# One Perceiver layer on one core: paired value blocks in cross attention, and routed experts in three split terms

**Profiler page.** How to read it: one execution, slowest core, us unless ns; L and a number is a source line. 1 busy time by engine, 2 the same in 40 slices (tenths; PEclk the granted TensorE clock), 3 DMA queues, 4 the chain that set the end, 5 groups by cost and what they waited for, 6 DMA issues and landing times. The chain is left out here.

```text
span 3029.8 us, 44905 instructions
## 1 busy us (share of the span) xinstructions
PE 2971.4 (98%) x15813; PEld 1762.5 (58%) x15813; DVE 1830.8 (60%) x1606; ACT 1361.5 (45%) x1888; POOL 48.2 (2%) x43
## 2 busy tenths in 40 slices
PE   8999999999899999999999999999999999999998
PEld 4888888888433333333333333355544888888886
DVE  4544444444799999999999999764664111111111
ACT  3121211211698888888898888443610111111110
POOL 0000000000000000000000000000001000000000
PEclk9999999999999999999999999999999999999999
DMA  5555555556555545454555455302051888787884
GB/s 203 183 186 189 193 188 178 189 194 191 140 129 126 131 116 133 113 133 116 123 124 126 123 126 122 100 15 70 1 212 52 303 311 309 300 310 305 305 306 173
DMA packets 230454, 518.59 MB, mean 171 GB/s; under 512 B 18114, under 2 KB 84290, under 8 KB 200764
## 3 DMA queue, kind: packets, MB, share of 16 engines
q1 hardware_dynamic: 226764, 508.79, 52.3%
q0 software_dynamic: 3584, 8.39, 1.2%
HBM read 403.66 MB, written 113.44 MB: 171 GB/s over the span
## 5 line engine op out<-in xcount | busy, mean ns | idle before, releaser
L845 DVE TENSOR_TENSOR AC<-AC,PR 128x2048 f32<-128x2048 f32 x496 | 1093.7, 2285 | 6.7 <-ACT PR L808 6.7
L808 ACT ACTIVATE PR<-PS 128x1024 f32<-128x1024 f32 x1024 | 994.0, 1023 | 144.5 <-DVE AC L845 98.3
L713 PE MATMUL PS<-QS,KS 128*128 128x512 f32 x2048 | 645.0, 436 | 18.9 <-ACTq L817 9.2
L713 PEld LDWEIGHTS PS<-QS,KS 128*128 128x128 f32 x2048 | 320.9, 189 | 549.9 <-ACT PR L808 518.8
L760 PE MATMUL PS<-PR,VC 128*32 128x512 f32 x4096 | 547.3, 606 | 1.0 <-ACT PR L808 1.0
L1694 ACT ACTIVATE SE<-PS,GB 128x128 f32<-128x128 f32 x256 | 73.1, 368 | 642.1 <-PE PS L1651 642.0
L369 ACT ACTIVATE KH<-PS,bk_s 128x512 fp32r<-128x512 f32 x128 | 88.1, 688 | 561.3 <-PE PS L420 561.3
L276 DVE SCALAR_TENSOR_TENSOR KL<-PS,bk_s,KH 128x512 fp32r<-128x512 f32 x128 | 95.7, 751 | 269.0 <-ACT KH L369 269.0
L1651 PEld LDWEIGHTS PS<-XE,EW 128*128 128x128 f32 x2048 | 233.2, 192 | 12.0 <-issue 12.0
L1651 PEld LDWEIGHTS PS<-AT,EW 128*128 128x128 f32 x2048 | 232.9, 192 | 12.5 <-issue 12.5
L1651 PE MATMUL PS<-AT,EW 128*128 128x128 f32 x2048 | 233.8, 275 | 1.7 <-DVEq L1733 1.7
(11 more groups left out here) (169 smaller groups left out, 2174.6 us busy)
## 6 DMA issues: line engine op xcount, KB each, us to landing
KS<-kh_d SPq DMA_DIRECT2D x256, 256.0 KB
EW<-in_up_w SPq DMA_DIRECT2D x64, 1024.0 KB, 4.8
EW<-in_gw SPq DMA_DIRECT2D x64, 1024.0 KB, 6.9
EW<-in_down_w SPq DMA_DIRECT2D x64, 1024.0 KB, 9.0
AT<-in_ctx SPq DMA_DIRECT2D x32, 1024.0 KB, 5.7
kh_d<-KH SPq DMA_DIRECT2D x32, 1024.0 KB, 4.4
kl_d<-KL SPq DMA_DIRECT2D x32, 1024.0 KB, 6.5
v_d<-VS SPq DMA_DIRECT2D x128, 256.0 KB, 3.0
```

The costliest lines, as they stand in the source:

```text
L713: m = pe.matmul(PS[:, 2 * slot + jj, :], KS[s][:, j, t * P:(t + 1) * P], QS[x_][:, j, :], start=True, stop=True)
L808: nc.scalar.activation(PR[t][:, 2 * hp:2 * hp + 2], PS[:, 2 * slot:2 * slot + 2, :], ACT.Exp, scale=SCALE).then_inc(s_exp, 1)
L845: v.tensor_tensor(a[:], a[:], PR[t][:], ALU.add).then_inc(s_acc, 1)
```

**Starting point.**

| what | value |
|---|---|
| time, median of 3 | 3031.3 us |
| the profiled execution: its own time, its span | 3031.67 us, 3029.8 us |
| granted TensorE clock, mean | 0.994 |
| busy: PE / DVE / ACT | 2971.4 / 1830.8 / 1361.5 us |
| stretch 660 to 1950 us: PE / DVE / ACT busy | 1268.86 / 1198.01 / 1020.10 us |
| stretch 2330 to 3030 us: PE / DVE / ACT busy | 688.11 / 106.69 / 73.10 us |
| data moved in the stretch 2330 to 3030 us | 288 GB/s |

**Computes.**

```python
# cross attention: 16 heads of width 32, 512 queries on 8192 context rows, per batch
q, k, v = ln(x) @ Wq.T + bq, ctx @ Wk.T + bk, ctx @ Wv.T + bv
x = x + softmax(q @ k.T / sqrt(32)) @ v @ Wo.T + bo
# windowed self attention, window 7, with a latent map of keys and values
x = x + window_attention(ln(x))
# 16 experts; each takes the 128 tokens that score highest for it
h = ln(x); s = sigmoid(h @ gate_w.T); score, ids = top_k(s.T, 128)
xin = h[ids]                                      # (16, 128, 512)
up = xin @ up_w.T + up_b; g = xin @ gw.T + gb     # (16, 128, 2048)
eo = (silu(g) * up) @ down_w.T + down_b           # (16, 128, 512)
x = x + scatter_add(eo * score, ids) + shared_ffn(h)
```

**Change tried.** In attention the values of two tiles are taken together after eight scores; scores go one by one through a ring of seven PSUM banks (a pair of banks that are not neighbours gets two exponentials in place of one), `PR` has ten buffers, VectorE adds 59 of 64 tiles (the first two of each accumulator in one add), and five tiles per group are summed by TensorE with a matmul with ones. The loops are written out. In the experts each weight tile is split on the chip in a high fp32r part (a copy on ScalarE) and the rest (a subtraction on VectorE); tokens and hidden values are split too, they stand still in TensorE, and the weights move, 512 columns at a time, three matmuls for each product. Biases come in by a matmul, and the hidden values are transposed on TensorE. Six raw tiles and five split pairs are kept. The loops of the experts are written out too.

```diff
 @@ cross attention, tables
-        SLOTS, PAIRS = 3, NCH // 2
-        OUTB, SUMB = 2 * SLOTS, 2 * SLOTS + 1
+        LEAD, OUTB = 7, 7
+        RING, BUFS, KEPT = 7, 10, list(range(GT - 5, GT))
+        ADDED = [q for q in range(GT) if q not in KEPT]
+        def bank_tables():
+            ring = deque((k, None, 0) for k in range(RING))
+            banks, sums = [], []
+            for m in range(NM):
+                g, v = divmod(m, J * GT)
+                if g and v == LEAD + BATCH:
+                    sums.append(ring.popleft())
+                if g and v == LEAD + BATCH + 2 * (RING - 1):
+                    ring.appendleft((sums[-1][0], "reciprocal", g))
+                banks.append(ring.popleft())
+                ring.append((banks[-1][0], "exp", m // 2 + 1))
 ...
-            PR = [sb(f"PR{i}", [P, J, SQ]) for i in range(KT)]
+            PR = [sb(f"PR{i}", [P, J, SQ]) for i in range(BUFS)]
 @@ cross attention, TensorE
+                def column_sums(bank, src, start=False, stop=False):
+                    for j in range(J):
+                        m = pe.matmul(PS[j * DH:(j + 1) * DH, bank, :], ones[:], src[:, j, :], start=start, stop=stop)
+                    return m
+                def denominator(bg):
+                    bank = take(*SUMS[bg])
+                    for q in KEPT:
+                        column_sums(bank, PR[(bg * GT + q) % BUFS], start=q == KEPT[0])
+                    pe.wait_ge(s_acc, (bg + 1) * MARKS)
+                    column_sums(bank, AC[bg % 2][0])
+                    column_sums(bank, AC[bg % 2][1], stop=True).then_inc(s_l, 1)
+                for m in range(LEAD):
+                    score(m)
+                for p in range(BG * GT // 2):
+                    bg, q = divmod(2 * p, GT)
+                    for m in range(p * BATCH + LEAD, min((p + 1) * BATCH + LEAD, NM)):
+                        score(m)
+                    pe.wait_ge(s_exp, 4 * p + 4)
+                    values(2 * p)
+                    values(2 * p + 1)
+                    if bg and q == 0:
+                        denominator(bg - 1)
 @@ cross attention, ScalarE
+                    if second == first + 1:
+                        nc.scalar.activation(PR[tile % BUFS][:, 2 * hp:2 * hp + 2], PS[:, first:first + 2, :], ACT.Exp,
+                                             scale=SCALE).then_inc(s_exp, 1)
+                    else:
+                        nc.scalar.activation(PR[tile % BUFS][:, 2 * hp], PS[:, first, :], ACT.Exp, scale=SCALE)
+                        nc.scalar.activation(PR[tile % BUFS][:, 2 * hp + 1], PS[:, second, :], ACT.Exp,
+                                             scale=SCALE).then_inc(s_exp, 1)
 @@ cross attention, VectorE
+                        if i in (1, 3):
+                            dve.wait_ge(s_exp, 2 * tile + 2)
+                            v.tensor_tensor(a[i // 2][:], PR[(tile - 1) % BUFS][:], p[:], ALU.add).then_inc(s_acc, 1)
+                        elif i >= 4:
+                            dve.wait_ge(s_exp, 2 * tile + 2)
+                            dve.wait_ge(s_acc, bg * MARKS + i - 3)
+                            v.tensor_tensor(a[i % 2][:], a[i % 2][:], p[:], ALU.add).then_inc(s_acc, 1)
 @@ experts, weights
+        RAWS, PAIRS = 6, 5
+        def load_raw(sp, n):
+            kind, S = TILES[n]
+            if n >= RAWS:
+                sp.wait_ge(s_lo, n - RAWS + 1)
+            src = {"g": gw, "u": up_w, "d": down_w}[kind]
+            sp.dma_start(RAW[:, n % RAWS], src[S // FC, S % FC]).then_inc(s_raw[n % RAWS], 16)
+        def weights_hi(act, n):
+            act.wait_ge(s_raw[n % RAWS], 16 * (n // RAWS + 1))
+            if n >= PAIRS:
+                act.wait_ge(s_used, n - PAIRS + 1)
+            nc.scalar.activation(WH[n % PAIRS][:], RAW[:, n % RAWS], ACT.Copy).then_inc(s_hi, 1)
+        def weights_lo(dve, n):
+            dve.wait_ge(s_hi, n + 1)
+            nc.vector.tensor_tensor(WL3[n % PAIRS][:], RAW[:, n % RAWS], WH[n % PAIRS][:].bitcast(F32), ALU.subtract).then_inc(s_lo, 1)
 @@ experts, TensorE
+                def rows_product(kind, S, bank):
+                    e, k = divmod(S, FC)
+                    n = NTH[kind, S]
+                    bias(bank, e * FC + k, 0 if kind == "g" else 1)
+                    pe.wait_ge(s_lo, n + 1)
+                    hi, lo = WH[n % PAIRS], WL3[n % PAIRS]
+                    terms = [(x, w, c) for c in range(DC) for x, w in ((XEH, hi), (XEH, lo), (XEL, hi))]
+                    for i, (x, w, c) in enumerate(terms):
+                        m = pe.matmul(PS[:, bank, :], x[e % 2][:, c, :], w[:, c, :], start=False, stop=i == len(terms) - 1)
+                    m.then_inc(s_used, 1)
+                gate(0)
+                up(0)
+                for S in range(STEPS):
+                    if S + 1 < STEPS:
+                        gate(S + 1)
+                    turn_hidden(S)
+                    if S + 1 < STEPS:
+                        up(S + 1)
+                    down(S)
+                    if S % FC == 1 and S // FC + 1 < E:
+                        turn_rows(S // FC + 1)
 @@ experts, ScalarE (VectorE in the same order: rest of the split, hidden_lo, split, hidden, split)
+                for S in range(STEPS):
+                    if S % FC == 2 and S // FC + 1 < E:
+                        rows_hi(S // FC + 1)
+                    split(3 * S + PAIRS)
+                    hidden_hi(S)
+                    split(3 * S + PAIRS + 1)
+                    if S + 1 < STEPS:
+                        silu(S + 1)
+                    split(3 * S + PAIRS + 2)
```

More of the change, by code:

```diff
@@ L598, in program @@
                  + [f"pj{i}" for i in range(4, TT)] + ["g07", "u07", "dn0", "dn1"] + [f"t3{i}" for i in range(4, TT)] + ["gate1", "dn2", "dn3"]
[L599 removed]
+                 + [f"{w}1{f}" for f in range(FS) for w in "gu"] + ["dn4", "dn5", "topk", "dn6", "dn7", "rows0"])
         HB = {name: (i % 4, i // 4) for i, name in enumerate(ORDER)}
@@ L697, in _ @@
                 sp.dma_start(WO[:], wo).then_inc(s_wo, 16)
-                all_groups(sp, group)
+                sp.wait_ge(s_row, 4)
+                for N in range(1, BG * NCH):
+                    bg, n = divmod(N, NCH)
+                    if n == 0:
+                        if bg >= 2:
+                            sp.wait_ge(s_s, (bg - 1) * 2 * GT)
+                        load_queries(sp, bg % 2, bg)
+                    if N >= 2:
+                        sp.wait_ge(s_s, (N - 1) * UN)
+                    load_keys(sp, N % 2, N, bg % B * NCH + n)
+                    if N >= 2:
+                        sp.wait_ge(s_pv, (N - 1) * KT)
+                    load_values(sp, N % 2, N)
             @block.gpsimd
@@ L708, in _ @@
             def _(pe):
[L709 to L720, removed]
@@ L722, in denominator @@
-                def denominator(x_):
-                    for j in range(J):
[L725 to L773, removed]
@@ new lines, in values @@
+                def values(tile):
+                    bg, q = divmod(tile, GT)
+                    N, t = divmod(tile, KT)
+                    if t == 0:
+                        pe.wait_ge(s_v[N % 2], (N // 2 + 1) * 16)
+                    if q == 0 and bg:
+                        pe.wait_ge(s_o, bg)
+                    for j in range(J):
+                        m = pe.matmul(PS[j * DH:(j + 1) * DH, OUTB, :], VC[N % 2][:, t, j * DH:(j + 1) * DH],
+                                      PR[tile % BUFS][:, j, :], start=q == 0, stop=q == GT - 1)
+                    m.then_inc(s_pv, 1)
@@ L780, in _ @@
                 output_projection(pe, 0)
                 output_projection(pe, 1)
[L782 to L786, removed]
+                denominator(BG - 1)
+                output_projection(pe, 2)
+                output_projection(pe, 3)
             @block.scalar
@@ L790, in copied_out @@
                 def copied_out(bg):
-                    act.wait_ge(s_pv, bg * GT + GT + 2 * KT)
+                    act.wait_ge(s_pv, bg * GT + GT)
                     nc.scalar.activation(AT[:, bg, :], PS[:, OUTB, :], ACT.Copy).then_inc(s_o, 1)
[L794 to L798, removed]
-                                slot = (phase + s * UN + u) % SLOTS
-                                t, hp = divmod(u, 2)
-                                act.wait_ge(s_s, N * UN + 2 * GU + u + 1)
-                                if hp == 0:
-                                    act.wait_ge(s_pv, N * KT + KT + t + 1)
-                                    if s == 1:
-                                        act.wait_ge(s_acc, (bg * PAIRS + i) * ADDS + ADDS + t + 1)
-                                    else:
-                                        act.wait_ge(s_acc, (bg * PAIRS + i) * ADDS + KT + t + 1)
-                                nc.scalar.activation(PR[t][:, 2 * hp:2 * hp + 2], PS[:, 2 * slot:2 * slot + 2, :], ACT.Exp,
-                                                     scale=SCALE).then_inc(s_exp, 1)
```

(215 more changed lines are left out.)

282 lines of the change are left out of this document (107 added, 175 removed).

**After the run.** New time over old: 0.9615, so faster.

The changed kernel takes 2915.2 us (median of four runs, 2913.69 to 2915.47) beside 3031.3 us for the kernel before: a ratio of 0.9615, 95% interval 0.9599 to 0.9632. It is 116 us faster. The profiled execution has a span of 2913.7 us.

What follows compares the result with a forecast made beforehand. The prediction took VectorE to bound attention, with ScalarE close behind, and TensorE to bound the expert loop. From 3031 us it took 60 for attention and 77 for the experts and added 8 for the first splits: 2902 us, range 2855 to 2960.

Steps and rivals of the forecast that it cites:

- attention was set at 60 us: Cross attention: estimated at 1175 us before and 1115 us after the change, 60 us less.
- the experts with their start were set at 77 - 8 = 69: Expert loop: 64 steps save 77 us; starting the first splits costs about 8 us.
- VectorE sets the pace, ScalarE is close behind, TensorE saves half of the changes, and attention goes from 1175 to 1115 us: Attention: VectorE's adds, 2.2 us each, set the pace; ScalarE follows at 994 us; TensorE halves score-value changes; 60 us less.
- About 107 us less on VectorE: Attention: 57 of 62 adds stay per group and no copies: 40 x 2.2 plus 19 us less on VectorE.
- ScalarE must wait for TensorE once a batch: Attention: with seven banks and eight scores to a batch, ScalarE waits briefly for TensorE; no separate size given.
- Five more sums on TensorE cost about 39 us: Attention: TensorE sums five more tiles per group; 15.5 us for two accumulators in eight groups make about 39 for five.
- A step needs 9.3 us, TensorE is full, the splits fit beside it: Expert step: 38 products 8.0 us, transposes about 1.3, before 7.0 and 3.5; VectorE 8.3 and ScalarE about 7 fit.
- 0.21 or less: Expert loop: TensorE time in us per 512 columns of split product, from 3072 in 645 us.
- The weights must arrive at 340 GB/s; a cap near 310 would cost 52 of the 77 us: Expert loop: weights need 340 GB/s, which no row shows; a cap near 310 would leave 25 of the 77 us.
- The rival that the splits on ScalarE and VectorE would follow each other without overlap: Expert loop: splits of 1.91 and 2.28 us in sequence, step 12.6, loop 134 us more, near 3110; chance of slower 0.04.

**Why the prediction was nearly right, and which of its terms were not.**

The main cause of the outcome is the expert loop: 87.9 of the 116 us. Each of its 64 steps fell from 10.69 us (an expert took 42.76 us) to 9.28 us on an engine that was full before and after, because the products take less of TensorE's time. That TensorE sets the step is shown by leaving eight matmuls out of each: the kernel then took 56 us less. Exchanging the attention alone gave 20.6 us, so that the experts and the middle account for the other 95.

**The total, 2902 us with a range of 2855 to 2960, held** (2915.2 us), but two terms of the sum were mis-sized in opposite directions: attention was set at 60 us and gave 23, the experts with their start were set at 77 - 8 = 69 and gave 88; the middle, which had no term, became 4.5 us shorter. That the total came out within 13 us is in part luck.

**VectorE sets the pace, ScalarE is close behind, TensorE saves half of the changes, and attention goes from 1175 to 1115 us: this is the step that failed, in its size.** Of the 37 us by which its 60 us were too many, 30.5 are the start: attention took 1144.5 us before, not 1175. The end, 1121.3 us, came near the forecast of 1115, but the prediction gives no sum for either figure. About 107 us less on VectorE was right (1093.7 us of adds and 19.0 of copies before, 969.6 + 36.7 us of adds after); what it left open is why so little of that is won.

VectorE did set the pace before: with half of each add left out the old kernel ran 34 us faster. But the engine behind it was TensorE, not ScalarE. Per group TensorE had 64 x 2.12 + 1.94 = 137.6 us of work, VectorE 1133.12 / 8 = 141.6 us, and the group took 143.1 us. With the adds halved PE was busy for 1103.11 us of 1110.9, near 8 x 137.6 = 1101; the 1133.71 us of before hold short waits. The prediction never added up TensorE's own time. The change takes VectorE to 1033.29 / 8 = 129.2 us, but TensorE needs 32 x 4.13 + 6.3 = 138.5 us, a little more than before: pairing saves 0.11 us a pair, 3.5 us a group, and the five sums cost 4.5. A group now takes 140.2 us. Halving the adds in the changed kernel changes its time by 1 us, and leaving the five sums out gives 34.4 of 36 us: the bound went from VectorE to TensorE's sequence of scores, values and sums, and the gain was the small distance between them.

That sequence is not work alone. The prediction saw that with seven banks and eight scores ScalarE must wait for TensorE once a batch (0.30 us). It did not see the answer to it: the seventh score waits for the exponential that this delays, and TensorE loses about 0.23 us a pair, some 57 us in all. Without that, pairing would be worth about 0.34 us a pair, an estimate from the starts in the same trace (two times 2.12 against 3.90 us). This part is read from the trace; no run took the wait away, so how much of it the kernel would win back is not shown.

**Five more sums on TensorE cost about 39 us: right in size** (51 us of sums in place of 15.5, and 34 us of time when left out). They are not a loss: with all tiles added on VectorE and no such sums the kernel took 2933.5 us, 18 us more, because TensorE then stood for 36.7 us at the ends of seven groups for VectorE's last adds and ran the sums after these waits at half clock.

**A step needs 9.3 us, TensorE is full, the splits fit beside it: right, but the 9.3 is luck, from two errors that cancel.** The matmul costs 0.228 us, not 0.21 or less. The prediction divided 645 us of a stretch by the 3072 matmuls that the code has; the projection of the context went on to 773 us, only 2588 of them start in the first 660 us, and they start 0.234 us apart. The row itself had a count, 2700 matmuls of all kinds. The transposes and their changes cost 0.35 us, not 1.3, for which the prediction names no row. That the splits run ahead was right: in 540 us of the loop PE waits for nothing, with VectorE at 482 and ScalarE at 387 us. The old step was longer than assumed (10.69, not 10.5 us), which made the gain 88 us. The work itself explains the step: before, a step had products worth 12 matmuls of 512 columns in float32, at 0.86 us (two records of 0.43 us) each 10.3 us; afterwards it has 36 fp32r matmuls at 0.228 us, 8.2 us, beside the biases, 0.5 us, and the transposes. The Trainium skill, page "FP8 and Floating Point Precision", section "TensorE Precision Notes", says that true float32 takes four passes through the array, high by high to low by low. The trace agrees, with 0.86 / 0.228 = 3.8; the changed kernel computes three of the four products.

**The weights must arrive at 340 GB/s; a cap near 310 would cost 52 of the 77 us: there was no such cap.** They came at 345 GB/s. With eight matmuls left out of each step they came at 380, and the kernel took 2859.1 us, 56 us less. The rival that the splits on ScalarE and VectorE would follow each other without overlap, 12.6 us a step, did not come about either: the step was 9.28 us, and in that shorter run VectorE was busy for 480 of 490 us. The run also says how far the loop stands from its next limit: about 56 us.

**The middle.** The change also moves the choice of tokens behind one more down product of the shared feed-forward, which neither its description nor the prediction names, and TensorE no longer waits 5.4 us for it; before, the granted clock was 0.50 right after that wait. Against that stand 4.4 us of sums of the last group, which fall in this stretch. In the profiled execution the first expert matmuls started at half clock (last section), and that loss is in the 606 us of the experts.

**What to carry to other kernels.**

Add up, for the same unit of work, the time of every engine that is nearly full before you take work from the busiest: what you can win is the distance to the second one, and what you move to that one comes off it. Take the time of TensorE from start to start, since its busy time hides short waits. Where a batch needs more buffers than the ring has, look whether its last members wait for its first. A float32 product on a full TensorE gets cheaper as three fp32r products if two other engines have room for the splits; the room is counted per step against the new, shorter step. Before a rate is read from a stretch, see that the stretch holds the whole of the work that is divided by it.

**What the runs showed of the hardware that was not expected.**

TensorE's clock fell to half after a wait of 1.9 us, but not in every run. In the changed kernel TensorE is idle for 1.9 us before the first expert matmul, and the stretches around that point show the granted clock (third number from the end) at 1.00, then about half, then full again; at half the 512-column matmuls start 0.43 us apart in place of 0.23.

```profile
2300.00:2305.20 5.20, 5.20 (x14) 2.23 (x12) 4.34 (x3) 0.00 (x0) 0.00 (x0) 1.00 0.27 101
2305.20:2307.70 2.50, 0.60 (x6) 0.40 (x4) 1.38 (x2) 0.77 (x2) 0.00 (x0) 1.00 0.28 105
2307.70:2311.20 3.50, 3.50 (x9) 2.74 (x10) 1.73 (x1) 3.50 (x2) 2.44 (x3) 0.52 0.74 264
2311.20:2315.00 3.80, 3.80 (x18) 3.14 (x17) 2.76 (x2) 2.44 (x3) 3.28 (x2) 0.99 1.01 416
```

```profile
2308.56 0.63 PE L1663 MATMUL PS<-WL,XEH 128*128 128x512 f32 x1
2308.99 0.63 PE L1663 MATMUL PS<-WH,XEL 128*128 128x512 f32 x1
```

That is the lower of the two levels, 1.2 GHz, for some 3.5 us, which costs about 1.7 us. The kernel before was idle for 1.7 us at the same place and kept 1.00. But four other runs of the changed kernel have the same code up to this point and the same idle time, 1.90 us: with two terms in gate and up the clock fell too (0.53), while without the kept sums, with half of each add, and with all tiles added on VectorE it stayed at 1.00 for the first 3.5 us. So the length of the wait alone did not decide it; what did, no run shows. With all tiles added on VectorE the wait of 5.55 us at the end of a group is followed by a granted clock of 0.50 and sums whose busy time is 3.64 us in place of 1.90: such a wait costs about 1.7 us more than its length.
